# A two-layer decoder on one core: high and low parts at the head of the attention steps, ranks within the shared products, and the ends of the first expert stage reordered

**Profile.** How to read it: one execution, slowest core, us unless ns; L and a number is a source line. 1 busy time by engine, 2 the same in 40 slices (tenths; PEclk the granted TensorE clock), 3 DMA queues, 4 the chain that set the end, 5 groups by cost and what they waited for, 6 DMA issues and landing times.

```text
span 636.4 us, 12947 instructions
## 1 busy us (share of the span) xinstructions
PE 572.3 (90%) x4865; PEld 348.1 (55%) x4865; DVE 361.8 (57%) x793; ACT 257.0 (40%) x528; POOL 305.8 (48%) x384
## 2 busy tenths in 40 slices
PE   4989997998599999999978698778999997899898
PEld 3545665444256666655655266544555554456477
DVE  3435774999636455443655477465676754953231
ACT  1223554000456566643434245434556554203340
POOL 1608763989645454320045587558689862300000
PEclk8797999999589999998989699897999998899999
DMA  7299209000015333331108990011220021005611
GB/s 253 67 177 236 118 2 398 25 0 0 2 40 182 100 100 103 106 92 61 65 0 150 175 280 3 2 42 43 65 87 1 3 89 64 0 13 193 242 43 59
DMA packets 31549, 58.54 MB, mean 92 GB/s; under 512 B 3915, under 2 KB 22877, under 8 KB 29441
## 3 DMA queue, kind: packets, MB, share of 16 engines
q1 hardware_dynamic: 30629, 55.47, 30.4%
q10 hardware_dynamic: 860, 2.26, 1.0%
HBM read 49.77 MB, written 6.63 MB: 89 GB/s over the span
## 4 chain that ended last, share of the span: by engine, by line
PE 57%; DVE 17%; POOL 6%; DMA 4%; issue 4%; ACT 2%; SPq 1%; POOLq 0%; DVEq 0%; ACTq 0%
PE PS L1298 52%; DVE R L1115 3%; PE PS L1302 3%; DVE R L1112 3%; POOL R L580 3%; DVE mx L1086 3%; DMA R<-qk_scr 2%; DMA R<-in_experts_dram 2%; DVE xn L964 1%; SPq L416 1%; PE PS L1321 1%; DVE X L954 1%; DVE stats L949 1%; POOL rstd L532 1%; POOL VP L554 1%
## 5 line engine op out<-in xcount | busy, mean ns | idle before, releaser
L1298 PE MATMUL PS<-R 128*128 128x256 f16 (+5 forms) x1880 | 207.8, 281 | 4.3 <-DVE R L1163 2.4
L1298 PEld LDWEIGHTS PS<-R 128*128 128x128 f16 (+4 forms) x1880 | 130.0, 105 | 84.9 <-issue 48.8
L788 ACT ACTIVATE R<-PS 128x512 f32<-128x512 f32 x128 | 69.5, 594 | 93.1 <-PE PS L1298 93.0
L1086 DVE TENSOR_REDUCE mx<-PS 128x4 bf16<-128x512 f32 x128 | 82.3, 685 | 42.8 <-PE PS L1298 35.0
L580 POOL TENSOR_TENSOR R<-mx,causal 128x512 bf16<-128x512 bf16 x64 | 66.8, 1065 | 53.5 <-DVE mx L1086 38.5
L1298 PE MATMUL PS<-xnT,R 128*128 128x512 f16 (+1 forms) x348 | 86.8, 391 | 1.4 <-ACT xnT L702 1.4
L580 POOL TENSOR_TENSOR R<-mx,R 128x512 bf16<-128x512 bf16 x64 | 65.6, 1046 | 15.5 <-DVE mx L1086 8.2
L1154 DVE TENSOR_TENSOR R<-R,wr 128x512 f32<-128x512 f32 (+1 forms) x46 | 33.0, 717 | 59.1 <-ACT R L866 58.9
L866 ACT ACTIVATE R<-PS,small 128x512 f32<-128x512 f32 (+1 forms) x50 | 34.3, 687 | 60.0 <-PE PS L1298 59.9
L1298 PEld LDWEIGHTS PS<-xnT,R 128*128 128x128 f16 (+1 forms) x348 | 34.7, 101 | 34.6 <-issue 4.2
L531 POOL TENSOR_SCALAR veps<-mv 128x1 f32<-128x1 f32 (+1 forms) x30 | 7.2, 241 | 83.9 <-DVE mv L950 83.8
(11 more groups left out here) (196 smaller groups left out, 808.1 us busy)
## 6 DMA issues: line engine op xcount, KB each, us to landing
R<-in_experts_dram SPq DMA_DIRECT2D x6, 1536.0 KB, 9.4
R<-qk_scr SPq DMA_DIRECT2D x48, 128.0 KB, 5.9
qk_scr<-R SPq DMA_DIRECT2D x16, 256.0 KB, 4.2
wr<-g_scr SPq DMA_DIRECT2D x16, 256.0 KB, 3.1
R<-in_w_dram SPq DMA_DIRECT2D x1, 3200.0 KB, 18.6
R<-in_w_dram SPq DMA_DIRECT2D x1, 3168.0 KB, 11.3
R<-in_toe_dram SPq DMA_DIRECT2D x1, 2048.0 KB, 13.6
wr<-g_scr SPq DMA_DIRECT2D x10, 192.0 KB, 2.7
```

What stands on the lines that cost most here:

```text
L788: s.activation(PTm[:, n % 4, 4 * k:4 * k + 4, :], bank(2 + (2 * n + k) % 3).rearrange("p (h q) -> p h q", h=4), ACT.Exp, scale=c["sc"]).th ...
L1086: v.tensor_reduce(mx[:, n % 4, 4 * k:4 * k + 4], bank(k).rearrange("p (h k) -> p h k", h=4), AX.X, ALU.max).then_inc(S("att_mx"), 1)
L1298: return nc.tensor.matmul(o_, l, r, start=start, stop=stop)
```

**Timings so far.**

| what | value |
|---|---|
| median of 3 runs | 639.66 us |
| profiled execution | 638.09 us, its span 636.4 us |
| TensorE matmul busy | 572.3 us (90%) |
| VectorE / ScalarE / GpSimd busy | 361.8 / 257.0 / 305.8 us |
| granted TensorE clock, mean | 0.938 of full speed |
| chain that ended last | PE 57%, DVE 17%, POOL 6%, DMA 4%, issue 4% |

**Reference program.**

```python
x = x + L0_attn(ln(x))     # 16 heads, causal
x = x + L0_xattn(ln(x))    # long convolution of v*k by head, gated by ctx, plus skip
x = x + L0_ffn(ln(x))      # returns u + 2 shared + 16 routed experts (top 4), hidden 176, relu
x = x + L1_attn(ln(x))     # 16 heads, causal, biases
x = x + L1_xattn(ln(x), ctx)   # 32 query heads, 8 key groups, two masks
x = x + L1_ffn(ln(x))      # shared expert + 32 experts, 4 per token, capacity 40, top groups
```

**Change tried.** Seven orders change; no arithmetic is added or taken away. (1) In attention steps with lag 10, ScalarE's high part and GpSimd's low part stand at the head of the step, ahead of copies, exponentials and masks. (2) The units of the first expert stage begin with two blocks of half 0, then two of half 1. (3) VectorE normalises batches 0 to 3 after six of the eight updates; TensorE turns them, runs `up(0)` and `up(1)`, and only then turns batches 4 to 7 and computes the scores. (4) The cross attention's values are computed between the transposes of the convolution's output. (5) At the end of half 0 of the expert stage VectorE updates two batches in each of two units, and normalises two in each of two later ones. (6) The rank matmuls come before the last shared product. (7) VectorE makes the one-hot matrices `Pm` before the gate values, and the load of experts 16 to 19 waits for `w3` too.

```diff
-        UNITS = ([(blk, half) for blk in range(NB0 - TAIL) for half in range(NH)]
+        UNITS = ([(blk, half) for half in range(NH) for blk in range(PLAIN)]
+                 + [(blk, half) for blk in range(PLAIN, NB0 - TAIL) for half in range(NH)]
                  + [(blk, half) for half in range(NH) for blk in range(NB0 - TAIL, NB0)])
...
@@ sync
             sp.wait_ge(S("gather_ps"), 1)
+            sp.wait_ge(S("w3"), 1)
             experts(16, 20)
...
@@ gpsimd, attention(run), head of the step (and high_part in the same way on scalar)
+                    c, b = batch_at(run, t, 10)
+                    if c and c is not SELF0:
+                        low_part(STAGE[c["n"]] + 1, b)
                     c, u = unit_at(run, t, 0)
...
                     if c is SELF1:
                         add_row(CROSS, 4, b)
-                    c, b = batch_at(run, t, 10)
-                    if c and c is not SELF0:
-                        low_part(STAGE[c["n"]] + 1, b)
...
@@ scalar
-            for b in range(4):
-                high_part(2, b)
-            for b in range(B):
-                xnt(2, b)
-                if b + 4 < B:
-                    high_part(2, b + 4)
-                if b == 4:
+            for half in range(NH):
+                for b in range(4 * half, 4 * half + 4):
+                    high_part(2, b)
+                for b in range(4 * half, 4 * half + 4):
+                    xnt(2, b)
+                if half == 0:
                     weights_high("w16r", cen16[:, 0], cenT)
                     weights_high("w16r", rw16[:, 0], rwT)
...
                 if i == 2:
                     cross_keys()
+                if i == 4:
                     gates()
...
@@ vector
-            for b in range(B):
+            for b in range(6):
+                conv_update(b)
+            for b in range(4):
+                normalise(2, b)
+            for b in range(6, B):
+                conv_update(b)
+            for b in range(4, B):
                 normalise(2, b)
...
-                if HALF_DONE[0] + 2 <= i < HALF_DONE[0] + 6:
+                late = i - HALF_DONE[0]
+                if late in (2, 3):
                     dve.wait_ge(S("down0"), HALF_DONE[0] + 1)
-                    flat_update(0, i - HALF_DONE[0] - 2)
-                if i == HALF_DONE[0] + 6:
-                    for b in range(4):
+                    for t in range(2 * late - 4, 2 * late - 2):
+                        flat_update(0, t)
+                if late in (5, 6):
+                    for b in range(2 * late - 10, 2 * late - 8):
                         normalise(3, b)
...
             v.tensor_copy(selb1, sel1).then_inc(S("selb1"), 1)
+            (wait for rank_ps, vl1, the eight Pm)
             (six operations on gt1)
-            (wait for rank_ps, vl1, the eight Pm)
...
@@ tensor
                     ins = tr(PS[:, 6 + b % 2, m * P:(m + 1) * P], oT[:, m, b * P:(b + 1) * P])
                 ins.then_inc(S("convT_ps"), 1)
-            for b in range(B):
-                xnt(2, b)
+                cross_values(b)
...
+            for b in range(4):
+                xnt(2, b)
+            pe.wait_ge(S("xnT_ready"), 2 * B + 4)
+            up(0)
+            up(1)
+            for b in range(4, B):
+                xnt(2, b)
             pe.wait_ge(S("xnT_ready"), 3 * B)
             (scores)
-            up(0)
-            up(1)
             cross_keys()
+            up(2)
+            up(3)
             pe.wait_ge(S("gf0"), 1)
             (transposes of the gates)
-            cross_values()
-            up(2)
             pe.wait_ge(S("g0T"), NH)
...
             for i in range(N0):
-                if i + 3 < N0:
+                if 1 <= i < N0 - 3:
                     up(i + 3)
-                if i == 1:
+                if i == 2:
                     pe.wait_ge(S("kx_lo"), NH)
                 down(i)
...
                 for w in range(2):
+                    if (j, w) == (NH * DC - 1, 1):
+                        ranks()
                     pe.wait_ge(S("w16s1_lo"), w + 1)
```

More of the change, by code:

```diff
@@ L656, in _ @@
                 rstd_of(2, b, 4)
-            for b in range(B):
-                low_part(2, b)
+                for b2 in range(b, b + 4):
+                    low_part(2, b2)
             pool.wait_ge(S("small"), 16)
@@ L760, in attention @@
                         weights_high("w16s1", W16s1[:, w, 0], WTs[1][:, w])
+                    c, b = batch_at(run, t, 10)
+                    if c and c is not SELF0:
+                        high_part(STAGE[c["n"]] + 1, b)
                     c, u, n = turn_at(run, t, 5)
@@ L790, in attention @@
                                          ACT.Exp, scale=c["sc"]).then_inc(S("att_exp"), 1)
-                    c, b = batch_at(run, t, 10)
-                    if c and c is not SELF0:
-                        high_part(STAGE[c["n"]] + 1, b)
             act.dma_start(WTs[0][:, :, :, :], A["wt_a0"]).then_inc(S("w_a0"), 16)
@@ L1118, in _, with conv_update @@
                         skipped(i // 4)
-            for b in range(B):
+            def conv_update(b):
                 dve.wait_ge(S("convT_ps"), b + 1)
@@ L1227, in _ @@
             v.tensor_copy(selb1, sel1).then_inc(S("selb1"), 1)
[L1228 to L1233, removed]
             dve.wait_ge(S("rank_ps"), 1)
@@ L1244, in _ @@
             dve.wait_ge(S("Pm"), B)
+            link(v.tensor_tensor(gt1, sel1, rs1, ALU.mult))
+            link(v.tensor_reduce(su1, gt1, AX.X, ALU.add))
+            link(v.tensor_scalar(su1, su1, 1e-20, None, ALU.add))
+            link(v.reciprocal(rc1, su1))
+            link(v.tensor_tensor(gt1, gt1, rc1.unsqueeze(2).broadcast_to([P, B, E1]), ALU.mult))
+            link(v.tensor_scalar(gt1, gt1, SCALE1, None, ALU.mult))
             for part in range(3):
@@ L1376, in cross_keys, with cross_values @@
                     ins.then_inc(S("kx_ps"), 1)
[L1378 to L1382, removed]
+            def cross_values(b):
+                for dc in range(DC):
+                    ins = mm(PS[:, 3, b * 64:(b + 1) * 64], ctxT[:, dc, b * P:(b + 1) * P], wkv[:, 1, dc, :], dc == 0, dc == 1)
+                if b == B - 1:
+                    ins.then_inc(S("vx_ps"), 1)
             def cross_queries(q, cc):
@@ L1603, in up @@
                 ins.then_inc(S("up0_ps"), 1)
+            for b in range(4):
[5 more added lines that the diff above has]
+                xnt(2, b)
+            pe.wait_ge(S("xnT_ready"), 3 * B)
+            pe.wait_ge(S("w16r_lo"), 1)
+            for b in range(B):
+                ins = three(PS[:, 2, b * NR:(b + 1) * NR], lambda n, dc: xnT16[:, n, dc, b * P:(b + 1) * P],
+                            lambda n, dc: cen16[:, n, dc, :])
+            ins.then_inc(S("score0_ps"), 1)
             def down(i):
@@ L1663, in _, with ranks @@
             ins.then_inc(S("score1_ps"), 1)
+            def ranks():
+                pe.wait_ge(S("selb1"), 1)
+                pe.wait_ge(S("const"), 8)
+                for b in range(B):
+                    o_ = PS[:, 3, b * E1:(b + 1) * E1]
+                    for b2 in range(b):
+                        mm(o_, onesb[:, :], selb1[:, b2, :], b2 == 0, False)
+                    ins = mm(o_, before[:, :], selb1[:, b, :], b == 0, True)
+                ins.then_inc(S("rank_ps"), 1)
             WT = WTs[1]
@@ L1675, in _ @@
                 ins.then_inc(S("s_ps"), 1)
[L1677 to L1684, removed]
             pe.wait_ge(S("s_up"), NH * DC)
```

**Effect.** Faster: a run takes 3.7% less time than it did.

The kernel after takes 616.18 us (median of 4 runs, 615.42 to 617.25) against 639.98 us in the runs beside it: ratio 0.9633, interval 0.9594 to 0.9672, so 21.0 to 26.0 us less (the medians differ by 23.8 us). The profiled execution took 617.25 us with a span of 615.5 us, 20.9 us under the span before; its mean granted clock is 0.964 where it was 0.938. The two profiles hold 12,946 and 12,947 instructions, as a change of order alone should leave them.

The account below looks back on a forecast made before the run. TensorE was taken to bound nearly the whole span, so its waits and low clock count in full. Terms of 5 + 2.5 + 5 + 1 + 1.5 = 15 us, discounted a little, took 639.7 to 626 us, range 619.5 to 633.

Parts of the forecast that it names:

- the four places: Start of the first expert stage, its end, the attention and the routing, where TensorE stands or runs at a low clock.
- the sum of 15 us: All terms of the forecast gain added: 5 + 2.5 + 5 + 1 + 1.5 us.
- The attention's terms: TensorE's waits for the low part: 5 us less in the first attention, 1 us likely in the cross attention.
- Three such waits: 5 us: First attention: TensorE waits about 1.7 us per batch for the low part behind masks; three waits go, 5 us.
- 1 likely: Cross attention: the same wait for the low part, 0.29 us eight times; 2 us less at most, 1 likely.
- Routing, 1.5 us forecast: Before the gather: ranks and one-hots made earlier take 1.5 us off the wait of 3.06 us.
- Start of the first expert stage, 5 us forecast: Values between transposes, half 0 normalised about 2 us earlier, two up products before half 1 is turned: 5 us less.
- the gate chain: Start of the first expert stage: scores, VectorE and transposes limit after the change; estimated gain there 5 us.
- End of that stage, 2.5 us forecast: First expert stage's last units: the 2.42 us wait goes with the variances two units earlier, 2.5 us less.
- The way to slower: Attention: ScalarE and GpSimd stand at the step's head, exponentials and masks come 1.5 us late: 649 us; slower 0.03.
- The discount: Whole kernel: the summed gain of 15 us discounted a little, so that 639.7 falls to 626 us.

**Why the prediction was wrong.**

The kernel became 21.0 to 26.0 us faster (616.18 us against 639.98); 626 us was forecast, with 619.5 as the lower bound. The direction was right, and at each of the four places the wait that was named shrank or went; the sum of 15 us was too small. The attention's terms were mis-sized, and what a wait costs beyond itself, in clock, was left out.

**Main cause: the low part of each normalised batch no longer stands behind GpSimd's masks.** TensorE, in program order, had stood before 12 of the 16 turnings of a batch in the second self attention and the cross attention until that subtraction came; with the subtraction earlier in GpSimd's order 11 of these waits were gone. With the subtraction alone moved to the head of the step the kernel took 625.46 us against 638.86 (ratio 0.9773); with ScalarE's high part alone moved, 638.47 against 639.90 (0.9989, nothing). By the traces it shortened its stretch by 12.2 us, about half of the whole gain.

**The step that failed: the waits of the attention, "Three such waits: 5 us", plus "1 likely" for the cross attention.** The wait was read rightly from one row (1.69 us), but three is only the number of such waits up to 413 us. The waits summed by releaser from the middle of the self attention to the end of the cross attention show five, 8.7 us: two more, of 1.54 and 2.31 us, lie in the passage to the cross attention. In that attention seven waits summed to 5.0 us: five of 0.29, one of 0.96 and one of 2.58 us, of which the last stays, so that 2.4 went. Together 11.1 us of these waits went, against 6 forecast. About 3 us of other waits took their place, so TensorE stood 8.2 us less in all.

**Left out in the same step: the clock behind such waits.** In the five traced kernels with the low part at its old place the granted clock fell at two or three places of this stretch, in the three with it at the head at one; by an estimate from the windows (a microsecond at 0.50 counts as half lost) that cost 5.1 to 7.7 us against 1.5 to 1.7 us. Fewer waits and less time at the low clock make up the 12.2 us by which the stretch shrank (mean 206.3 to 194.1 us); the two head moves together gave 14.2 us in the times (11.1 to 17.5).

**Routing, 1.5 us forecast for the shorter wait before the gather.** That wait fell from 3.06 to 1.18 us, 1.9 us. Left out was the clock again: after the gap of 3.06 us the gather's first stretch ran at 0.60 of the full clock, after the one of 1.18 us at 1.00, and its first 96 matmuls took 17.48 us in both kernels with the shorter wait against 18.80 to 20.27 us in the six others. The reordering of ranks and one-hots alone gave 2.9 us (0.8 to 5.1).

**Start of the first expert stage, 5 us forecast: near the upper end of what was measured.** The part alone gave 3.1 us in the times (1.3 to 4.8); in place it was worth 5.3 us in its own trace and 2.9 us in that of the whole change. The forecast said that the gate chain (scores, VectorE, transposes) would then limit. It was the step behind it: the transposes had ended at 184.48 us, but ScalarE, busy with the expert stage's own work, copied the gates from 186.05 to 187.10, and TensorE waited 2.67 us. The saving of 4.2 us at the first down product shrank to 2.9 us by the last bias product, as the first down products ran at the low clock (2.74 us where 1.47 is usual); in the other trace, behind the same wait, they did not (1.49 us). That the two early up products would still run partly at the low clock (4.84 and 3.87 us, against 4.97 before) wasn't foreseen.

**End of that stage, 2.5 us forecast.** The wait for the last units fell from 2.42 to 1.35 us rather than to nothing, but the 24 matmuls behind it took 2.80 instead of 4.39 us, at full clock. In place the whole was worth 2.4 us, near the forecast by two errors that cancel; in the times 1.2 us (-0.8 to 3.3), so what reaches the end stays open.

**The way to slower** (exponentials and masks late by 1.5 us in each of 16 batches) didn't come about. With the low part alone at the head GpSimd did stand, up to 2.7 us at a batch, but TensorE reads a mask two steps after it is made, and those steps covered it: that kernel was as fast as the one with both moves (625.46 and 624.59 us).

**The discount and the range.** The discount from 15 to 14 us and the lower bound, 5 us beyond the sum's end, allowed for terms that fail, not for waits left uncounted and the clock behind them, which can only add.

**What to carry to other kernels.**

In a software pipeline with fixed program order, look on every side engine for a short operation whose input is early and whose reader is the bounding engine, standing behind long work with readers two steps away; put it first, even if the side engine then stands. Price it with one row, but count it with the waits summed by releaser over the whole stretch, passages between stages included. Then look at the granted clock behind those waits, in windows: where it falls, taking the waits away can give that time back too, as it did here in the attention and at the gather. Compare more than one trace, since the clock behind one and the same wait was low in one kernel here and full in another (2.74 and 1.49 us for the same 12 matmuls behind 2.67 us).

**What the runs showed of the hardware.**

The granted clock fell with TensorE recorded as busy throughout: 0.50 in 290 to 292 us of the kernel before, behind a stretch that mixed float32 bias products of only 18 rows with float16 ones. The same products showed a fall in five of the eight traced kernels and none in three (the whole change, the reordered start of the first expert stage alone, and the kernel with both head moves), so they are not shown to be its cause. By the Trainium skill's page "TensorE: Matmul & The Clock Gate" (Part 1: The HAM clock gate) the default state is throttled and activity releases it, and the engine's clock has two levels, 1.2 and 2.4 GHz. The trace has the two levels, a granted clock of 0.50 and of 1.00, with 2.74 and 1.47 us for six matmuls of 512 columns; no run here shows why the clock fell while the engine was recorded as busy.

The waits for transfers vary from kernel to kernel by more than some parts of the change are worth: 3.42 to 5.65 us for the first keys and 1.51 to 3.17 us in sum for the loads of late experts, over the eight kernels traced. Over 38 further executions of the kernel before the times lay between 635.25 and 643.47 us and the mean clock between 0.933 and 0.949, with the slower ones mostly at the lower clock; the kernel after, with fewer gaps, kept to 615.42 to 617.25 us at 0.964 in all four.
